# The maximum of a score chunk in the last pair of heads: one operation per head instead of one for both

**Trace summary.** The page is one execution under the profiler, slowest core; times in us unless marked ns, Lnnn a source line. Parts: engine busy times, 40 slices in busy tenths (PEclk is TensorE's granted clock), DMA queues, the critical chain, the costliest instruction groups (busy, mean ns, idle before and its releaser), DMA issues.

```text
span 889.1 us, 25238 instructions
## 1 busy us (share of the span) xinstructions
PE 855.1 (96%) x10041; PEld 559.2 (63%) x10041; DVE 679.0 (76%) x1395; ACT 674.2 (76%) x1991; POOL 454.4 (51%) x816
## 2 busy tenths in 40 slices
PE   9999999999999999999999999999999999998964
PEld 5476567765776567665776566656776565766743
DVE  4897766796779966787668766797758889797883
ACT  4888887688768887688768887687768888777542
POOL 1274684407941297348440296307952666618623
PEclk9999999999999999999999999999999999999986
DMA  3000000000000000000000000000000000000000
GB/s 101 7 6 2 2 2 1 14 2 2 2 14 2 1 2 3 14 1 1 3 14 1 2 2 3 14 1 2 2 4 2 2 2 1 8 2 8 7 13 18
DMA packets 10115, 6.46 MB, mean 7 GB/s; under 512 B 784, under 2 KB 10000, under 8 KB 10000
## 3 DMA queue, kind: packets, MB, share of 16 engines
q1 hardware_dynamic: 10000, 4.85, 1.9%
HBM read 3.75 MB, written 1.05 MB: 5 GB/s over the span
## 4 chain that ended last, share of the span: by engine, by line
PE 88%; DVE 5%; POOL 3%; ACT 2%; issue 1%; POOLq 0%; ACTq 0%; DVEq 0%
PE ring L1056 28%; PE y_ps L1099 25%; PE ring L1081 17%; PE ring L1026 7%; PE ring L1113 3%; PE ring L1038 3%; ACT probs L794 2%; DVE negmax L885 1%; PE ring L1197 1%; PE ring L1177 1%; POOL probs L723 1%; PE ring L1185 1%; PE ring L1064 1%; POOL rstd L727 1%; POOL x_lat L737 1%
## 5 line engine op out<-in xcount | busy, mean ns | idle before, releaser
L794 ACT ACTIVATE probs<-ring,negmax 128x512 f32<-128x512 f32 (+3 forms) x640 | 389.0, 631 | 62.6 <-DVE negmax L888 52.0
L723 POOL TENSOR_SCALAR probs<-probs,scales 128x512 f32<-128x512 f32 (+3 forms) x576 | 359.9, 650 | 2.5
L888 DVE TENSOR_REDUCE negmax<-ring 128x1 f32<-128x512 f32 (+3 forms) x568 | 303.0, 599 | 23.6 <-PE ring L1056 20.6
L1056 PE MATMUL ring<-k_low,qT 64*128 64x512 f32 (+3 forms) x896 | 211.2, 576 | 3.4 <-ACT probs L794 1.7
L876 DVE COPY turned<-ring 128x512 f32<-128x512 f32 (+1 forms) x287 | 171.5, 652 | 47.6 <-PE ring L1081 47.4
L1099 PE MATMUL y_ps<-turned,v_low 128*64 128x256 f32 (+1 forms) x1664 | 197.2, 375 | 0.0
L1081 PE MATMUL ring<-ident,probs 64*128 64x64 f32 x4352 | 160.3, 225 | 6.7 <-issue 4.1
L1081 PEld LDWEIGHTS ring<-ident,probs 64*128 64x128 f32 x4352 | 147.6, 139 | 22.5 <-issue 17.3
L767 ACT COPY turned<-ring 128x512 f32<-128x512 f32 (+1 forms) x289 | 144.0, 573 | 17.5 <-PE ring L1081 17.1
L703 POOL TENSOR_TENSOR rowsum<-factor,rowsum 128x8 f32<-128x8 f32 (+2 forms) x48 | 10.4, 216 | 277.3 <-ACT factor L803 277.1
L1099 PEld LDWEIGHTS y_ps<-turned,v_low 128*64 128x64 f32 x1664 | 112.3, 137 | 54.5 <-issue 9.5
(11 more groups left out here) (111 smaller groups left out, 695.9 us busy)
## 6 DMA issues: line engine op xcount, KB each, us to landing
resid<-in_L_attn_x_dram SPq DMA_DIRECT2D x2, 512.0 KB, 4.7
out_dram<-ffn SPq DMA_DIRECT2D x8, 128.0 KB, 1.8
w_qp<-in_L_attn_w_q_dram SPq DMA_DIRECT2D x8, 64.0 KB, 2.4
w_kp<-in_L_attn_w_kv_up_dram SPq DMA_DIRECT2D x8, 64.0 KB, 2.7
w_vp<-in_L_attn_w_kv_up_dram SPq DMA_DIRECT2D x8, 64.0 KB, 2.6
w_op<-in_L_attn_w_out_dram SPq DMA_DIRECT2D x8, 64.0 KB, 2.1
ffn<-in_L_ffn_w_down_dram SPq DMA_DIRECT2D x1, 176.0 KB, 2.5
ffn<-in_L_ffn_w_gate_dram SPq DMA_DIRECT2D x1, 128.0 KB, 2.5
```

The source lines that it names most:

```text
L723: pool.tensor_scalar(row, row, by, 1.0, ALU.mult, ALU.mult).then_inc(rows_scaled, 1)
L794: act.activation(probs_of(g, t, h, a, m), banks[bank_of(use, h)][:, 0:m], ACT.Exp, bias=negmax[:, g, t, h, c:c + 1], scale=1.0, accum_out= ...
L888: ins = dve.tensor_reduce(negmax[:, g, t, h, c:c + 1], banks[bank_of(use, h)][:, 0:m], AX.X, ALU.max, negate=True)
L1056: ins = pe.matmul(into[h][:, 0:m], qT[rows, i * P:(i + 1) * P], keys(p, rows, a, m), start=True, stop=not end)
```

**Old kernel.**

| what | value |
|---|---|
| time, median of 3 runs | 890.79 us (890.26 to 892.75) |
| the profiled execution's own time | 890.9 us |
| its span | 889.1 us |
| TensorE busy | 855.1 us (96%) |
| VectorE busy | 679.0 us (76%) |
| ScalarE busy | 674.2 us (76%) |
| GpSimd busy | 454.4 us (51%) |
| double maximum (L885), 36 operations | busy 37.3 us, from 632.4 to 801.0 us |
| single maximum (L888), 568 operations | busy 303.0 us, mean 599 ns of one |

**Task.**

```python
latent_kv = x @ w_kv_down                      # 2048 x 128
k, v = split(latent_kv @ w_kv_up)              # 16 heads of 64
q = x @ w_q
att = einsum('bqhd,bkhd->bhqk', q, k) * 64 ** -0.5
att = softmax(where(causal, att, -inf))
x = layernorm(x + (att @ v) @ w_out)
# feed-forward: activations and weights are put on a 4-bit grid in blocks of 16
gate, y = fp4_linear(x, w_gate), fp4_linear(x, w_up)     # 128 -> 352
x = layernorm(x + fp4_linear(silu(gate) * y, w_down))    # 352 -> 128
```

**Patch.**

```diff
-BOTH_HEADS = (LAST,)
+BOTH_HEADS = ()
```

**Effect.** Run time went up by 0.6%.

The changed kernel takes 896.54 us (median of 6 runs, 895.32 to 897.69); the kernel before, timed beside it, 891.41 us (6 runs, 890.06 to 892.75). The ratio is 1.006, with a 95% interval of 1.0049 to 1.007: slower by 5.1 us.

The account below looks back on a forecast made before the run. TensorE was taken to set the pace from 632 to 801 us, and the feed-forward chain through VectorE, GpSimd and ScalarE the end after 840 us; 890.8 + 0.5 - 2 + 5 = 894.3 us, range 884 to 907.

Parts of the forecast that it names:

- The extra work on VectorE: Last pair of heads: splitting 36 double maxima adds an estimated 2 us of VectorE work, some 0.5 us on the chain.
- The earlier start of ScalarE's exponentials: Last pair: the first head's exponential starts some 0.6 us sooner; at most 3.6 us comes back, 2 us counted.
- The order, 5 us lost: From the last pair's first scores onwards, splitting reorders VectorE, ScalarE and ring banks; 5 us later at the end.
- the picture behind the 5 us: Feed-forward tail: a block's quantisation falls behind four more maxima, 4.9 us late, and the end about as much.
- The other side: New order closes TensorE's gaps and shortens the last quantisation waits: ends 5 us earlier, 886 us; faster overall given 0.27.
- the 1.5 us that were counted for them: Single maxima at the end: 2 us gained by earlier exponentials, against 0.5 us lost to extra VectorE work.

**Why the prediction was right, and where it was not.**

The main cause of the slowdown of 5.1 us is the order that the list layout gives the engines after the last maximum, not the maxima. With single maxima, the changed kernel's order up to the last maximum and the old order from there on, the kernel took 888.76 us, 7 to 8 us less than the changed kernel's 896.54 (ratios to the kernel before 0.9978 and 1.006); with single maxima and the old order throughout, 890.46 us, the same as the kernel before (ratio 0.9992, interval 0.9982 to 1.0001). The forecast had the right sign and the right main term; one step of its picture of that term was wrong.

- *The extra work on VectorE, 2 us over the last pair and 0.5 us at the end.* Right in size: the maxima of the last pair were busy 69.0 us against 67.1, 1.9 us more. None of it can be seen at the end: with single maxima in the old order the kernel was not slower, and in the chain of waits from 690 us on the maxima have 4.1% of 204 us, 8.4 us, in the changed kernel against 9.4 us before.
- *The earlier start of ScalarE's exponentials, 2 us gained.* The mechanism is there: ScalarE waited 10.0 us for maxima with single ones in the old order, against 13.3 us with double ones, and from the first maximum of the last pair to TensorE's product up behind the last scores it was 167.7 us instead of 170.2, 2.5 us less. At the end of that kernel hardly anything of it was left (890.46 against 890.64 us). In its profile TensorE's granted clock was 0.50, the 1.2 GHz level, for 5 us after a wait of 2.08 us for GpSimd, where the kernel before had 1.00 after the same wait; the work behind the wait took 7.47 us instead of 4.62. With the new order kept and double maxima put back, the time rose from 896.54 to 900.22 us; that profile too has such a stretch (7.49 us instead of 4.79), so the 3.7 us are not the maxima's alone.
- *The order, 5 us lost.* Right in sign and place (the tail, where nothing covers it), and near in size: the same single maxima took 890.46 us in the old order and 896.54 us in the new one, 6.1 us, against the 5 that were counted. Not all of it falls in the tail: on the stretch that took 167.7 us with single maxima in the old order, the changed kernel took 170.0, so 2.3 us were lost before the last maximum, where they cancelled the gain above. Since the first of the two lost time to the clock in its profile and the second did not at that place, the order may cost more than these medians show.
- *How the order costs it.* The step that failed is the picture behind the 5 us: a block whose quantisation falls behind one more group of four maxima, late by 4 x 1.2 = 4.9 us. No quantisation was held up by maxima: at 820 us, after all of them, the two kernels were 0.11 us apart. That the 5 us came near is luck, since they were the length of four maxima. What happened instead lies in the last 70 us. TensorE takes up feed-forward transposes and products down ahead of the last rows' attention, so that the last output projection starts 6.0 us later (848.14 against 842.13 us). VectorE, in its order, waits for block 4's product down, the last of them, and does the last addition before it quantises block 6 (the next to last 256 rows); then it runs five steps of block 5's hidden row between the steps of that quantisation, which takes 6.5 us instead of 3.8. TensorE gets block 6 8.0 us later, and 3.5 us of that are won back. With double maxima and the old order up to 835 us, the new order from there on gave 896.59 us, the whole loss; there TensorE also waits 2.7 us for ScalarE and GpSimd in front of the moved pieces, which it does not in the changed kernel. With the last products with the values and the last projection moved ahead in the changed kernel and VectorE still waiting for block 4's result before block 6, the time was 896.7 us, no gain; with single maxima and the old order of all engines put back from 840 us on, it was 893.57 us.
- *The other side, 886 us by closed gaps.* Not in the order that the layout chose, but in part in a mixed one: single maxima with the new order up to the last maximum and the old one behind it gave 888.76 us, below the kernel before (ratio 0.9978, 0.9968 to 0.9987). There TensorE's wait of 2.08 us for GpSimd next to 820 us shrank to 0.40 us.

The sum of 894.3 us was 2.2 us under the measured 896.54 us: 0.6 us because the kernel before took 891.41 us beside it and not 890.8, and the rest because the order cost more than 5 us and the single maxima gave back less than the 1.5 us that were counted for them. Left open: whether the lower clock stood in every run of the kernels in whose one profile it stands, and which of the two engines' orders in the tail, TensorE's or VectorE's, would be worth more alone; they were put back together.

**What to carry to other kernels.**

Where a program lays out every engine's order from assumed lengths and preferences, a change of one step is two changes: the operation and the order of everything behind it. The layout's own end is worth reading before any run: by its assumed lengths `lay_out` ends at 855.1 us with joint steps and at 858.9 us with single ones, the sign that the chip then showed. Hold the old order to price the operation, and hold the operation to price the order; then graft the order before and after a cut to find where it costs. Set the granted clock of the profiles side by side before two of them are compared. In a tail that nothing covers, the piece to look for is one whose input is not there yet and that stands at the head of an engine ahead of work that is ready.

**What was not expected of the hardware.**

One double maximum over two banks (128x1024, 1.18 us busy) saves only 0.05 us over two single ones (0.61 us each), and its price is that the first head waits for both.

Seven of the eight kernels have a wait of TensorE for GpSimd of 2.08 to 2.10 us next to 820 us. Behind it the granted clock stayed at 1.00 in four profiles and was at 0.50, the 1.2 GHz level, for 5 us or more in three. It was 1.00 in the changed kernel (wait 2.10 us) and 0.50 from 820 to 825 us in the changed kernel with the last projection moved ahead (wait 2.09 us), though both do the same up to there. Eight matmuls of 128x256 then took 1.55 us instead of 0.87, and from their start to that of the next feed-forward transpose it was 6.06 us (820.07 to 826.13) instead of 3.64 (821.26 to 824.90). The same gap thus cost 2.4 us in one execution and nothing in another. A difference of that size between two profiles is not to be read as the change's before the granted clock of both has been compared; here it hid the gain of single maxima in the old order.
